# Contiguous operands in attention, two bias buffers, two residual places, and the last FFN block tile by tile

### Which function is being tuned?

```python
x = x + layernorm(attn(layernorm(x)))      # x: (4, 4096, 2048)
x = x + layernorm(ffn(layernorm(x)))

def attn(x):
    q, k, v = split(x @ W_qkv)             # each (b, s, 16 heads, 128)
    scores = einsum('bshd,bsHd->bshH', q, k) / sqrt(128)   # heads of one token against each other
    attn = einsum('bshH,bsHd->bshd', softmax(scores), v)
    return attn.reshape(b, s, 2048) @ W_out + b_out

def quantize(w):
    gamma = mean(abs(w))
    return clip(round(w / (gamma + 1e-8)), -1, 1)

def ffn(x):                                # w1, w2: (5632, 2048), w3: (2048, 5632)
    hidden = sigmoid(x @ quantize(w1).T) * (x @ quantize(w2).T)
    return hidden @ quantize(w3).T
```

### What does the change do?

In attention the 128 columns of K and of the turned weights are taken as they lie (head, then token) instead of being reordered to (token, then head). The mask becomes one on equal tokens in that order, V's rows are loaded in it by eight transfers per tile, and ScalarE writes the mixed heads head-major, so that the output product reads contiguous weights. The mix runs three steps after its scores instead of two. There are two bias buffers. The output product goes through its four column blocks in the order 3, 0, 1, 2 for chunk 1, with six slabs fewer resident and two loaded again. Chunk 1's residual rows have two places, and its norms go in four parts per four FFN slabs instead of three. The scale jobs are redistributed. The last block (512 columns) of chunk 1's last product runs four tiles together and then each tile by itself, its eleven quantized slabs kept in buffers of their own; ScalarE normalizes each tile as it is evicted, in halves, and the rows leave in halves.

```diff
 def scores(b):
-    kcols(kg[c], gi).rearrange("p (h t) -> p t h", t=8), start=True, stop=True)
+    kcols(kg[c], gi), start=True, stop=True)
 def mix(b):
-    kcols(ptb[b % 2], g4).rearrange("p (h t) -> p t h", t=8),
+    kcols(ptb[b % 2], g4), start=True, stop=True)
 def rows_part(g, k0, k1):
-    nb, i = divmod(r, 8)
+    nb, i = O_ORDER[c][r // 8], r % 8          # O_ORDER = ((0, 1, 2, 3), (3, 0, 1, 2))
-    q = qg[c][:].rearrange("p (t h) -> p h t", h=16)
-    ins = nc.tensor.matmul(pb[g % 3][:], q[:, k, i * 128:(i + 1) * 128],
+    ins = nc.tensor.matmul(pb[g % 3][:], kcols(qg[c], i * 16 + k),
 def mix_evict(b):
-    nc.scalar.activation(qg[c][:, t * 512:(t + 1) * 512], pb[6][:], AF.Copy).then_inc(s_at, 1)
+    nc.scalar.activation(
+        qg[c][:, t // 4 * 2048:t // 4 * 2048 + 2048].rearrange("p (h g t) -> p g h t", h=16, t=8)[
+            :, t % 4 * 4:t % 4 * 4 + 4, :, :],
+        pb[6][:].rearrange("p (g h t) -> p g h t", g=4, t=8), AF.Copy).then_inc(s_at, 1)
 def v_load(t):
-    sp.dma_start(out=v2[t % 2][:].rearrange("p (g d) -> p g d", g=16),
-                 in_=vscr[...].rearrange("(g t) (h d) -> t h g d", t=8, d=128)).then_inc(d_v2[t % 2], 16)
+    for r in range(8):
+        sp.dma_start(out=v2[t % 2][r:128:8, :].rearrange("p (g d) -> p g d", g=16),
+                     in_=src[r]).then_inc(d_v2[t % 2], 16)
-mask = np.where((p % 8)[:, None] == (p // 16)[None, :], 0.0, BIG).astype(bfdt)
+mask = np.where((p % 8)[:, None] == (p % 8)[None, :], 0.0, BIG).astype(bfdt)
...
-            for s in range(66):
+            for s in range(67):
...
-                if s >= 2:
-                    mix(s - 2)
+                if s >= 3:
+                    mix(s - 3)
...
 def bias_load(k):                              # SyncE
-        sp.wait_ge(s_oev, 8 * k)
+    elif k == 1:
+        sp.wait_ge(s_sc, 32)
+    else:
+        sp.wait_ge(s_oev, 8 * (k - 1))         # into biasb[k % 2]
...
 def xr_place(n):
+    return (n % 2, n // 2) if n < 8 else (2 + n % 2, n // 2 - 4)
...
-                if c == 0 and n <= 27:
-                    it, p = divmod(n - 1, 3)
+                if c == 0 and n <= 35:
+                    it, p = divmod(n - 1, 4)
...
-                if n in range(7, 31, 3):
+                if n in range(10, 42, 4):
...
-for _g in range(160, 192, 2):                  # scale jobs: at which group, how many
+for _g in range(160, 192):
+    if _g % 3 != 0:
+        G_AT[_g] = 1
+for _g in range(192, 224, 2):
+    G_AT[_g] = 1
+for _g in range(229, 253, 3):
     G_AT[_g] = 1
-for _n in range(26):                           # at which FFN slab, how many
-    N_AT[_n] = 2 - _n % 2
-for _n in range(31, 44):
-    N_AT[_n] = 1 + _n % 2
-for _n in range(44, 82):
-    N_AT[_n] = 2 - _n % 2
+for _n in range(0, 27, 2):
+    N_AT[_n] = 1
+for _n in range(40, 83):
+    N_AT[_n] = 1 if _n % 3 == 0 else 2
 def g_slot(j):
-    if j < J_F:
-        return j % 2
+    if j < J_O:
+        return j % 2
     if j < J_A:
-        return 6 + (j - J_F) % 3
+        return 7
...
+            for part in [(0, 1, 2, 3), (4,), (5,), (6,), (7,)]:      # the last block, TensorE
+                for kg4 in range(11):
+                    pe.wait_ge(s_q2, N_LAST + kg4 + 1)
+                    for i in part:
+                        if kg4 == 0:
+                            pe.wait_ge(s_yev, 32 + 16 + i + 1)
+                        for kk in range(4):
+                            k = kg4 * 4 + kk
+                            ins = nc.tensor.matmul(pb[i][:], hid[:, k * C + i * 128:k * C + i * 128 + 128],
+                                                   qlast[kg4][:, kk * 512:(kk + 1) * 512],
+                                                   start=(k == 0), stop=(k == MFF - 1))
+                        if kg4 == 10:
+                            ins.then_inc(s_y, 1)
...
-            for i in range(8):                                       # ScalarE, at the end
-                ln_rstd(LN_F, 8 + i)
-                ln_apply(LN_F, 8 + i, yf[1][i][:], yf[1][i][:])
+                        if c == 1 and nb == 3:                       # right behind the eviction
+                            ln_rstd(LN_F, 8 + i)
+                            for hh in range(2):
+                                half = yf[1][i][:, hh * 1024:hh * 1024 + 1024]
+                                ln_apply(LN_F, 8 + i, half, half)
```

More of the change, by code:

```diff
@@ L22 @@
 NSL = 3 * MFF
+N_LAST = 2 * NSL - 11
 EPS_LN = 1e-5
@@ L34 @@
 G_Q, G_K0, G_K1, G_O0, G_O1 = 64, 128, 160, 192, 224
-L_Q, L_K0, L_K1, L_O = 16, 32, 48, 64
+O_ORDER = ((0, 1, 2, 3), (3, 0, 1, 2))
+L_Q, L_K0, L_K1, L_O, L_END = 16, 32, 48, 64, 74
+O_RING = (0, 1, 2, 3, 4, 5, 14, 15, 4, 5)
 def slab_slot(n):
@@ L43, in slab_slot @@
         return (0, 4, 4, 0)[n // 4] + n % 4
-    return (n - L_Q + 4) % 6
+    if n < L_O + 6:
+        return (n - L_Q + 4) % 6
+    return 2 + n % 2
 def slab_count(n):
@@ L61, in slab_last, with out_slab @@
         return G_K1 + 2 * (n - L_K1) + 1
-    return 255
+    return (239, 239, 239, 239, 207, 207, 231, 231, 247, 247)[n - L_O]
+def out_slab(c, w):
+    if w in (4, 5):
+        return L_O + w + (0, 4)[c]
+    return L_O + O_RING.index(w)
 def slab_before(n):
@@ L106 @@
 J_K0 = GG[128][0]
-J_F = GN[0][0]
-J_A = GN[31][0]
-J_W2 = GN[44][0]
+J_O = [j for g in range(192, 195) for j in GG.get(g, [])][0]
+J_A = GN[40][0]
 def g_slot(j):
@@ L157, in build_program @@
     wob = [AT(f"wob{i}", [128, D], BF16, G0 + 4096 * i) for i in range(2)]
-    wob += [AT(f"wob{i + 2}", [128, D], BF16, K0 + 4096 * i) for i in range(8)]
+    wob += [AT(f"wob{i + 2}", [128, D], BF16, K0 + 4096 * i) for i in range(6)]
     v2 = [AT(f"vtile{i}", [128, D], BF16, V0 + 4096 * i) for i in range(2)]
@@ L173, in build_program @@
           [AT(f"yf1_{i}", [128, D], BF16, A1 + 4096 * i) for i in range(8)]]
+    qlast = [AT(f"qlast{i}", [128, D], BF16, Q0 + 4096 * i if i < 8 else A0 + 16384 + 4096 * (i - 8))
+             for i in range(11)]
     xf = [[AT(f"xf0_{i}", [128, D], BF16, A0 + 16384 + 4096 * i) for i in range(2)],
-          [AT(f"xf1_{i}", [128, D], BF16, Q0 + 4096 * i) for i in range(8)]]
+          [AT(f"xf1_{i}", [128, D], BF16, (S0, V0, V0 + 4096)[i]) for i in range(3)]]
     of = [[AT(f"of0_{i}", [128, D], F32, W0 + 8192 * i) for i in range(2)],
-          [AT(f"of1_{i}", [128, D], F32, A0 + 8192 * i) for i in range(4)]]
+          [AT(f"of1_{i}", [128, D], F32, (G0, A0, A0 + 8192)[i]) for i in range(3)]]
     sexp = [AT(f"sexp{i}", [128, 512], BF16, S0 + 1024 * i) for i in range(2)]
@@ L240, in slab_used, with xr_place, quantized @@
                 e.wait_ge(s_y, c * 32 + (r - 88) // 11 * 8 + 8)
+        def xr_place(n):
+            return (n % 2, n // 2) if n < 8 else (2 + n % 2, n // 2 - 4)
+        def quantized(n):
+            if n < N_LAST:
+                return qsl[n % 3]
+            return qlast[n - N_LAST]
         def staging(n):
@@ L262, in bias_load @@
                     sp.wait_ge(s_gp, 1)
[L263 to L265 removed]
+                elif k == 1:
+                    sp.wait_ge(s_sc, 32)
+                else:
+                    sp.wait_ge(s_oev, 8 * (k - 1))
+                nb = O_ORDER[k // 4][k % 4]
+                sp.dma_start(out=biasb[k % 2][:], in_=bout[nb:nb + 1, :].to_broadcast([128, 512])).then_inc(d_bias[k % 2], 16)
             def t2_tile(c, i):
@@ L288, in sync_program @@
             bias_load(0)
-            for k in range(1, 4):
-                v_load(7 + 2 * k)
-                v_load(8 + 2 * k)
+            bias_load(1)
+            for k in range(2, 5):
+                v_load(5 + 2 * k)
+                v_load(6 + 2 * k)
                 bias_load(k)
             v_load(15)
-            bias_load(4)
+            bias_load(5)
             t2_tile(0, 0)
-            bias_load(5)
-            sp.wait_ge(s_mm, 232)
-            ffn_slab(1)
+            bias_load(6)
             t2_tile(0, 1)
             t2_tile(0, 2)
-            bias_load(6)
+            bias_load(7)
             t2_tile(0, 3)
             sp.wait_ge(s_mm, 240)
+            ffn_slab(1)
+            t2_tile(0, 4)
+            t2_tile(0, 5)
+            sp.wait_ge(s_mm, 248)
             ffn_slab(0)
             ffn_slab(2)
-            t2_tile(0, 4)
-            t2_tile(0, 5)
-            bias_load(7)
             t2_tile(0, 6)
@@ L312, in sync_program @@
                 if n == 31:
-                    sp.wait_ge(d_t2[1], 128)
+                    sp.wait_ge(d_t2[1], 16 * 6)
                 ffn_slab(n)
-                if n in range(7, 31, 3):
-                    if n == 7:
+                if n in range(10, 42, 4):
+                    if n == 10:
                         sp.wait_ge(d_t2[0], 128)
-                    t2_tile(1, (n - 7) // 3)
+                    t2_tile(1, (n - 10) // 4)
             for i in range(8):
[L320 to L323, removed]
+                for hh in range(2):
+                    sp.wait_ge(s_fin, 8 + 2 * i + hh + 1)
```

(113 more changed lines are left out.)

65 lines of the change are left out of this document (35 added, 30 removed).

### Where does the old version spend its time?

One profiled execution on the slowest core, in us unless ns is written; L12 is line 12 of the kernel. 1 busy time (PEld: TensorE's weight loads), 2 busy tenths in 40 slices (PEclk: granted clock), 3 DMA queues, 4 the chain that ended last, 5 costly groups with the idle time before them and its releaser, 6 DMA issues.

```text
span 3091.1 us, 38325 instructions; the slowest of 8 cores (3066.7 to 3091.1 us)
## 1 busy us (share of the span) xinstructions
PE 2898.7 (94%) x13574; PEld 1370.0 (44%) x13574; DVE 1612.0 (52%) x1676; ACT 818.2 (26%) x1649; POOL 229.6 (7%) x420
## 2 busy tenths in 40 slices
PE   6999999999999796668999999999999999999994
PEld 3444444444566442223444444444444444444442
DVE  5200211255555564445577765555775577665554
ACT  4344442244333344443333000001431100000003
POOL 2011221100000000000111000000000000000000
PEclk9999999999999998879999999999999999999997
DMA  9478987855612865667899544444666444444443
GB/s 164 117 182 213 285 225 181 182 118 116 108 26 44 179 197 173 185 192 226 272 314 314 175 151 154 150 158 150 212 228 223 154 151 150 152 155 156 151 150 122
DMA packets 176212, 537.32 MB, mean 174 GB/s; under 512 B 78752, under 2 KB 86944, under 8 KB 140192
## 3 DMA queue, kind: packets, MB, share of 16 engines
q1 hardware_dynamic: 116128, 312.57, 32.6%
q0 software_dynamic: 59904, 222.32, 29.5%
HBM read 551.62 MB, written 33.55 MB: 189 GB/s over the span
## 4 chain that ended last, share of the span: by engine, by line
PE 83%; DMA 9%; ACT 3%; DVE 2%; issue 2%; POOL 0%; another core or an unknown queue 0%; SPq 0%; DVEq 0%; ACTq 0%; POOLq 0%
PE pb L992 34%; PE pb L1015 20%; PE pb L878 14%; PE pb L861 7%; DMA xbscr<-xr 4%; PE pb L899 4%; PE pb L943 2%; PE pb L923 2%; DMA xr<-x 2%; DMA vtile<-vscr 1%; ACT yt L455 1%; DVE stat L586 1%; DMA biasb<-bout 1%; DMA xt<-x 1%; ACT gst L463 1%
## 5 line engine op out<-in xcount | busy, mean ns | idle before, releaser
L992 PE MATMUL pb<-t2f,qsl 128*128 128x512 bf16 x5632 | 1244.7, 385 | 95.0 <-DVE qsl L713 50.7
L992 PEld LDWEIGHTS pb<-t2f,qsl 128*128 128x128 bf16 x5632 | 556.2, 99 | 782.5 <-issue 137.5
L713 DVE SCALAR_TENSOR_TENSOR qsl<-fst,hgam,qsl 128x2048 bf16<-128x2048 f32 x264 | 620.8, 2352 | 28.3 <-DVE qsl L711 0.9
L1015 PE MATMUL pb<-qsl,hid 128*128 128x512 bf16 x2816 | 608.4, 379 | 0.3
L711 DVE TENSOR_SCALAR qsl<-fst,hgam 128x2048 bf16<-128x2048 f32 x264 | 339.1, 1284 | 499.1 <-PE pb L1015 254.0
L878 PE MATMUL pb<-t1f,wsl 128*128 128x512 bf16 x2048 | 453.5, 379 | 0.0
L1015 PEld LDWEIGHTS pb<-qsl,hid 128*128 128x128 bf16 x2816 | 275.4, 98 | 333.0 <-issue 1.2
L463 ACT ACTIVATE gst<-gst 128x1024 f32<-128x1024 f32 x264 | 278.9, 1058 | 317.7 <-DMA gst<-w 314.9
L878 PEld LDWEIGHTS pb<-t1f,wsl 128*128 128x128 bf16 x2048 | 202.2, 99 | 240.9
L573 ACT ACTIVATE yf<-pb 128x512 bf16<-128x512 f32 x64 | 38.2, 597 | 1005.0 <-PE pb L1015 1005.0
L861 PE MATMUL pb<-wsl,t1f 128*128 128x512 bf16 x1024 | 226.8, 383 | 0.0
(11 more groups left out here) (61 smaller groups left out, 1276.1 us busy)
## 6 DMA issues: line engine op xcount, KB each, us to landing
fst<-w SPq DMA_DIRECT2D x264, 1024.0 KB, 5.8
gst<-w POOLq DMA_DIRECT2D x264, 512.0 KB, 8.3
wsl<-wqk POOLq DMA_DIRECT2D x48, 512.0 KB, 7.1
xt<-x POOLq DMA_DIRECT2D x16, 512.0 KB, 43.8
wsl<-wv POOLq DMA_DIRECT2D x16, 512.0 KB, 15.2
vscr<-vtok SPq DMA_DIRECT2D x64, 128.0 KB, 5.2
vtile<-vscr SPq DMA_DIRECT2D x16, 512.0 KB, 4.6
xr<-x POOLq DMA_DIRECT2D x16, 512.0 KB, 7.0
```

Of the source, the lines that this page charges most:

```text
L713: nc.vector.scalar_tensor_tensor(qsl[k][:], src[:], hgam[:, 4 + wi:5 + wi], qsl[k][:], ALU.is_lt, ALU.subtract).then_inc(s_q2, 1)
L992: ins = nc.tensor.matmul(pb[fg % 6][:], kcols(qsl[n % 3], k), t2f[c][:, k * C + sub * 512:k * C + sub * 512 + 512], start=(k == 0), stop=( ...
L1015: ins = nc.tensor.matmul(pb[i][:], hid[:, k * C + i * 128:k * C + i * 128 + 128], qsl[n % 3][:, kk * 512:(kk + 1) * 512], start=(k == 0), ...
```

### How fast was the old version?

| | before |
|---|---|
| time, median of 3 | 3089.36 us |
| the profiled execution's own time | 3092.62 us |
| its span, slowest core | 3091.1 us (cores 3066.7 to 3091.1) |
| TensorE busy | 2898.7 us, 94% |
| VectorE busy | 1612.0 us, 52% |
| ScalarE busy | 818.2 us, 26% |
| bytes moved by DMA | 537.32 MB, mean 174 GB/s |

### What did the forecast say?

Bounds: TensorE in attention, a chain of stores, loads and norms at the FFN turn, norm and output at the end. Terms 60 + 10 + 95 + 15 + 25 = 205 us saved, so 2884 us, range 2848 to 2932.

### Faster or slower?

Change in run time: -5.5%.

The changed kernel takes 2919.4 us (2917.78 to 2920.29); the ratio to the kernel before is 0.9446 with a 95% interval of 0.9428 to 0.9465. It is faster by 5.5%. The forecast was 2884 us, so the direction held and 35 of the forecast 205 us are missing. The span of the slowest core went from 3091.1 to 2918.7 us, by 172.4 us. All times here are of executions in which no die ran at a lower clock than the other, and their median where no single execution is named.

What follows compares the result with a forecast made beforehand.

Steps and rivals of the forecast that it cites:

- The turn: Turn into the FFN, 1120 to 1400 us: 95 of the 110 us above the clean rate come back.
- the second residual place: Turn into the FFN: two places for residual rows take store and reload out of VectorE's chain; no size of its own.
- fewer scale loads compete: Turn into the FFN: fewer scale loads compete there, part of the 95 us, with no size of its own.
- The store that was said to keep the second slab waiting: Turn into the FFN: the last store before the second slab still waits, so 95 of 110 us are counted back.
- The shorter products: Attention: eight products per step, read contiguously instead of strided, fall from 0.215 to about 0.1 us each, 60 us over 64 steps.
- the output weights: Out-projection: head-major output spares it strided weights, perhaps 10 us; the strided write moves to ScalarE.
- price a contiguous product at a transpose's mean busy time: Attention: products read contiguously should cost about what a transpose does, 0.1 us, the basis of the 60 us.
- VectorE and ScalarE have room: Attention, 700 to 925 us: both engines have room, VectorE being busy 125.53 of 225 us.
- the strongest way to the other side: Attention held by latency or one-buffer scale loads, turn by transfers; only bias and end gain, 3045 us; no separate chance given.
- The two bias buffers: Out-projection: of 19.3 us that it waits for evictions, held by the one bias buffer, 15 go.
- The end: Kernel's end: of 41 us after TensorE's work only the last tile's norm and store stay, about 16, a gain of 25 us.

### Why the prediction held, and where its sum failed

The main cause of the 5.5% is the turn into the FFN: the time from the first FFN product to the first product with w3 went from 730.2 to 608.1 us, 122.1 of 172.4 us. With one residual place, the norms over three slabs with early transposes, and the scale jobs all put back, and nothing else, it was 724.5 us again. Within it the pacing (norms and transposes) is the largest part: put back alone it cost 50.2 us, and 80.7 us where the single residual place was back already. The single place cost 32.2 us on top of the old pacing and 1.7 without it, and the scale jobs another 34.0; 5.7 us of the 122.1 stay without a cause.

**The turn, forecast at 95 of 110 us: right in kind, too small, and what it named first is the part that the changed kernel could do without.** The forecast named the second residual place first, as what takes store and reload out of VectorE's chain. Put back alone, one place cost 1.7 us (609.8 against 608.1); it counts only with the old pacing. What the traces show in its place is that a transpose no longer stands in SyncE's queue ahead of slab loads before ScalarE has its tile: SyncE waited 257.4 us for ScalarE there before, 37.9 after, and 173.2 with the old pacing put back. With that, VectorE gets ahead of TensorE, and a wait for residual rows (30.3 us with one place) no longer reaches TensorE. Whether the four-slab pacing or the later place of the transposes does more was not tried apart. That fewer scale loads compete was right: 34 us, at a DMA share of 0.97 when they are back under the new pacing, against 0.75 as changed. The term was too small for two reasons. The store that was said to keep the second slab waiting, for which 15 us were held back, did not show: TensorE waited 1.3 us at the whole turn. And the 110 us were counted only up to 1400 us; from there to 1700 us the kernel before did 1337 products where the clean rate of 0.2155 us gives 1392, which is about 12 us more.

**The shorter products, forecast at 60 us and 10 for the output weights: too small.** With the strided operands put back the kernel took 3000.99 instead of 2919.4 us, and the stretch from the first score product to the first FFN product was 81.4 us longer. The step that failed was to price a contiguous product at a transpose's mean busy time, 0.1 us; four of them took 0.22 us from start to start, against 0.89 strided. The Trainium skill's page "SBUF — State Buffer", section "Door 1: The DMA port swizzle", says that accesses within a 16-byte line run at full bandwidth and that crossing to a new line costs; the operand read before had its bf16 elements 16 bytes apart, and 0.89 against 0.22 us for four products agrees that this costs. The factor of four is this trace's; the page gives none. The output weights brought next to nothing: their loads went from 145 to 100 ns each, beside the products, and from the end of the last mix to the first FFN product it was 3 us longer with them strided, with the waits for scale loads in both.

**"VectorE and ScalarE have room": the step that failed.** It was read from busy shares, 125.53 and 85.73 us of 225. The scale jobs that the change puts into attention and the out-projection need little of ScalarE's time, but ScalarE works in order: it waited 30.9 us for one load behind eight weight slabs, and 89.7 us in the out-projection, and exponentials, evictions and norms waited behind it. TensorE lost 28.7 and most of 45.8 us. With the jobs moved to the turn, in three buffers instead of one, the stretch from the first score product to the first FFN product was 404.3 instead of 466.7 us: they cost 62.4 us there and saved 34 at the turn, so this part of the change loses 28 us, and the kernel without it took 2890.93 us. Whether the loss comes from the one buffer or from the load's place behind the weight slabs was not tried apart. The forecast had scale loads through one buffer only in the strongest way to the other side (its 3045 us should be 3049 by its own terms, 15 and 25 off 3089), not as a term of the sum. The Trainium skill's page "TensorE: Matmul & The Clock Gate", section "Architectural detail: the array is 16× 32×32, not 1× 128×128", calls the queues of ScalarE and VectorE strictly first in, first out; ScalarE's idle 30.9 us with exponentials behind it agree.

**The two bias buffers, forecast at 15 of 19.3 us: the wait they were meant for is gone, but covered.** VectorE waited 24.5 us for the bias before and not at all after. TensorE's wait for these evictions nevertheless grew to 45.8 us, as VectorE waited 70.9 us for norm values from ScalarE, which stood at scale loads; with those moved it was 5.1 us, 14.2 less than before. No run put one bias buffer back, so their own worth is not shown.

**The end, forecast at 25 us: right, 22.9.** This is read from the two traces; no run put the old end back. From TensorE's end to the end of the span it took 40.1 us before and 17.2 after. ScalarE normalizes a tile while TensorE multiplies the next, and only the last tile's chain stays:

```profile
2907.26 0.57 ACT L622 ACTIVATE yf<-pb 128x512 bf16<-128x512 f32 x1
...
2912.89 2.36 DVE L887 TENSOR_TENSOR of<-xf,yf 128x1024 f32<-128x1024 bf16 x2 [1.44 <-ACT yf L497]
```

ScalarE's eviction of the last tile starts 5.8 us behind TensorE's end, as the norm of the tile before it stands ahead of it.

Together: forecast 85 for attention, output weights and bias, 95 for the turn, 25 for the end; measured 29.5, 122.1 and 22.9. The range held because a large miss in one group of terms, 55 us, was half made good by another, 27 us, and that is luck. Of the 29.5 us, +81.4 (operands) and -62.4 (scale jobs) leave 10.5 us for the biases, the order of the blocks and the rest, which were not separated.

### What carries over to other kernels?

A busy share does not tell whether an engine has room for a job that waits for a transfer: an engine in program order stands at that job with all that follows, so ask what was issued ahead of the load in its queue and what stands behind the job. In a queue that mixes loads with transfers that wait for another engine, place the waiting ones late enough that their release has come; here that also settled what a second buffer is worth, 32.2 us while the queue stood and 1.7 once it did not. Moving background loads away from a stretch where transfers are full saved 34 us there and cost 62.4 us where they went, through one buffer; whether more buffers, or an issue ahead of the weight slabs, would have kept the gain was not tried.

### What was not expected of the hardware?

Products of 128 columns with a contiguous moving operand followed each other at 0.056 us (four in 0.22 us), a quarter of those with the operand 16 bytes apart; the profile's mean duration for them, 219 to 220 ns, hides that, and their busy sum (24.7 us for 256, 0.096 each) is 1.7 times as much, as in both the products overlap with their neighbours. The granted clock averaged 0.64 of full speed in the 35 us around the long wait in attention (746 to 781 us, in which TensorE stood for 28.7 us), a mean between its two levels of 1.2 and 2.4 GHz, and 0.99 in the next 119 us.
